# The last but one batch's ffn rows: scaled on ScalarE and GpSimd in place of VectorE

### What is the reference?

```python
x = x + attention(layernorm(x), wq, bq, wk, bk, wv, bv, wo, bo)   # rope, softmax
lhs = layernorm(x)
lhs_scale = max(|lhs|, axis=2) / 127        # one per token
rhs_scale = max(|rhs|, axis=0) / 127        # one per output channel
acc = int8(round(lhs / lhs_scale)) @ int8(round(rhs / rhs_scale))
x = x + acc * lhs_scale * rhs_scale
```

### Which lines change?

ScalarE reads batch 14's product from PSUM and multiplies each row by its `f_scale`, in halves, after its copies of `xqT`; it writes the same rows in `xnT`. GpSimd then multiplies each half by `rhs_scale` and adds the residual. VectorE's four scalings and its add are gone, and the sync engine waits for both halves before it stores the batch.

```diff
         def _(sp):
-            sp.wait_ge(next_final, 1)
+            sp.wait_ge(next_final, 2)
             sp.dma_start(out_tok[LAST - 1], ffn_rows(LAST - 1)[:, :, :]).then_inc(last_stored, 16)
...
         def _(pool):
...
+            for part in range(2):
+                two = slice(2 * part, 2 * part + 2)
+                pool.wait_ge(next_ffn_moved, part + 1)
+                nc.gpsimd.tensor_tensor(rows[:, two, :], rows[:, two, :], rhs_scale[:, :].unsqueeze(1).broadcast_to((P, 2, D)),
+                                        ALU.mult).then_inc(next_scaled, 1)
+                pool.wait_ge(next_scaled, part + 1)
+                nc.gpsimd.tensor_tensor(rows[:, two, :], residual(LAST - 1)[:, two, :], rows[:, two, :], ALU.add).then_inc(next_final, 1)
...
         def _(act):
...
                     last.then_inc(next_xqT, 1)
+                    for part in range(2):
+                        act.wait_ge(next_ffn, part + 1)
+                        for n in (2 * part, 2 * part + 1):
+                            last = nc.scalar.mul(ffn_rows(LAST - 1)[:, n, :], scores[0][:, part, n % 2 * D:(n % 2 + 1) * D],
+                                                 f_scale[:, n:n + 1])
+                        last.then_inc(next_ffn_moved, 1)
...
-            def move_next_ffn(half):
-                dve.wait_ge(next_ffn, half + 1)
-                for n in (2 * half, 2 * half + 1):
-                    last = nc.vector.scalar_tensor_tensor(
-                        out=ffn_rows(LAST - 1)[:, n, :], in0=scores[0][:, half, n % 2 * D:(n % 2 + 1) * D],
-                        scalar=f_scale[:, n:n + 1], in1=rhs_scale[:, :], op0=ALU.mult, op1=ALU.mult)
-                last.then_inc(next_ffn_moved, 1)
...
             shift_last(1)
-            move_next_ffn(0)
-            move_next_ffn(1)
             quantise_last(1)
-            dve.wait_ge(next_ffn_moved, 2)
-            nc.vector.tensor_tensor(ffn_rows(LAST - 1)[:, :, :], residual(LAST - 1)[:, :, :], ffn_rows(LAST - 1)[:, :, :],
-                                    ALU.add).then_inc(next_final, 1)
             finish_last(0)
             finish_last(1)
```

More of the change, by code:

```diff
@@ L318, in build @@
         next_ffn_moved = sem("next_ffn_moved")
+        next_scaled = sem("next_scaled")
         next_final = sem("next_final")
```

### What does the profiler show before the change?

One profiled execution on the slowest core, in us unless ns is written; L12 is line 12 of the kernel. 1 busy time (PEld: TensorE's weight loads), 2 busy tenths in 40 slices (PEclk: granted clock), 3 DMA queues, 4 the chain that ended last, 5 costly groups with the idle time before them and its releaser, 6 DMA issues.

```text
span 1095.1 us, 16576 instructions
## 1 busy us (share of the span) xinstructions
PE 1044.6 (95%) x5694; PEld 451.7 (41%) x5694; DVE 856.3 (78%) x1204; ACT 753.1 (69%) x1442; POOL 605.9 (55%) x648
## 2 busy tenths in 40 slices
PE   7579999999999999999999999999999999998986
PEld 5233333444444444444444444444444444432333
DVE  6596767788788878878887878788887888788756
ACT  2157777777677777777777777777777777776661
POOL 2271444739285574829567582947658293853141
PEclk9689999999999999999999999999999999999998
DMA  4312042323324243332324322341433233243011
GB/s 140 112 60 77 12 137 60 109 68 107 100 69 124 75 117 62 107 96 82 117 68 131 83 84 86 97 120 51 136 79 98 72 107 88 57 130 89 21 50 39
DMA packets 95078, 96.24 MB, mean 88 GB/s; under 512 B 15251, under 2 KB 90899, under 8 KB 94995
## 3 DMA queue, kind: packets, MB, share of 16 engines
q1 hardware_dynamic: 91682, 92.31, 29.4%
q10 hardware_dynamic: 3312, 2.89, 0.9%
HBM read 27.00 MB, written 8.88 MB: 33 GB/s over the span
## 4 chain that ended last, share of the span: by engine, by line
PE 88%; DVE 5%; DMA 2%; POOL 2%; ACT 1%; issue 1%; SPq 1%; DVEq 0%; POOLq 0%; ACTq 0%
PE y_acc L1197 22%; PE scoresT L1164 20%; PE scores L1179 19%; PE shared L1148 11%; PE shared L1139 10%; PE shared L1109 2%; DVE rowmax L872 1%; PE shared L1105 1%; PE shared L1132 1%; DMA yT<-recips 1%; PE scores L1252 1%; DMA xn<-in_L_attn_x_dram 1%; PE scores L1085 0%; ACT parts L585 0%; POOL xn L470 0%
## 5 line engine op out<-in xcount | busy, mean ns | idle before, releaser
L872 DVE TENSOR_REDUCE rowmax<-scores 128x2 f32<-128x1024 f32 x512 | 616.0, 1218 | 151.4 <-PE scores L1179 149.1
L640 ACT ACTIVATE probs<-scoresT 128x512 f32<-128x512 f32 x1024 | 595.8, 603 | 150.9 <-PE scoresT L1164 135.4
L1164 PE MATMUL scoresT<-q_stack,k_stack 98*128 98x512 bf16 x1024 | 389.3, 383 | 10.2 <-ACT probs L640 5.3
L1179 PE MATMUL scores<-k_stack,q_stack 96*128 96x512 bf16 x1024 | 307.9, 382 | 7.3 <-DVE rowmax L872 7.3
L1197 PE MATMUL y_acc<-probs,v_ones 128*17 128x512 f32 x2016 | 266.1, 600 | 0.0
L1164 PEld LDWEIGHTS scoresT<-q_stack,k_stack 98*128 98x128 bf16 x1024 | 98.4, 97 | 212.7 <-ACT probs L640 141.7
L1179 PEld LDWEIGHTS scores<-k_stack,q_stack 96*128 96x128 bf16 x1024 | 98.8, 99 | 113.2 <-DVE rowmax L872 18.0
L523 POOL TENSOR_TENSOR f<-x,f 128x1024 f32<-128x1024 f32 x14 | 33.4, 2386 | 154.6 <-DVE f L855 154.6
L624 ACT ACTIVATE qk<-shared,bqk 128x256 f32<-128x256 f32 x120 | 57.2, 477 | 76.7 <-PE shared L1139 76.7
L509 POOL TENSOR_SCALAR f<-f,f_inv 128x256 f32<-128x256 f32 x56 | 25.9, 482 | 119.4 <-DVE f_inv L940 119.4
L533 POOL TENSOR_TENSOR parts<-qk,cos_sb 128x512 f32<-128x512 f32 x30 | 50.2, 1673 | 54.5 <-ACT qk L624 54.5
(11 more groups left out here) (161 smaller groups left out, 951.7 us busy)
## 6 DMA issues: line engine op xcount, KB each, us to landing
q_stack<-parts SPq DMA_DIRECT2D x192, 128.0 KB
k_stack<-parts SPq DMA_DIRECT2D x186, 128.0 KB
xn<-in_L_attn_x_dram SPq DMA_DIRECT2D x16, 512.0 KB, 4.1
y_raw<-y_quad SPq DMA_DIRECT2D x120, 64.0 KB
yT<-recips SPq DMA_DIRECT2D x30, 256.0 KB
x<-in_L_attn_x_dram SPq DMA_DIRECT2D x15, 512.0 KB, 4.3
out_dram<-f SPq DMA_DIRECT2D x14, 512.0 KB, 5.2
q_stack<-maxparts SPq DMA_DIRECT2D x128, 4.0 KB, 2.6
```

What stands on the lines that cost most here:

```text
L640: nc.scalar.activation(probs[:, h % 8, kt, :], scoresT[kt % 2][:, :], ACT.Exp, scale=SCALE).then_inc(exp_done, 1)
L872: nc.vector.tensor_reduce(rowmax[:, g % 2, col:col + 2], scores[pair][:, :, :], AX.X, ALU.max).then_inc(rowmax_done, 1)
L1164: nc.tensor.matmul(scoresT[kt % 2][:, :], k_stack[:, b % 2, h, kt * P:(kt + 1) * P], q_stack[:, b % 2, h, :], start=True, stop=True).then_ ...
L1179: last = nc.tensor.matmul(scores[pair][:, u, :], q_stack[0:ROWS, b % 2, h, qt * P:(qt + 1) * P], k_stack[0:ROWS, b % 2, h, :], start=True, ...
```

### How fast was the old version?

| | |
|---|---|
| time, median of 3 (us) | 1095.83 (1094.44 to 1097.75) |
| the profiled execution's own time (us) | 1096.93 |
| its span (us) | 1095.1 |
| TensorE, VectorE, ScalarE, GpSimd busy | 95%, 78%, 69%, 55% |
| chain of waits over the whole span | TensorE 88%, VectorE 5% |
| batch 14's ffn matmuls in the tail (us from the start) | 1082.22 to 1083.27 |
| batch 14's scaling on VectorE | 1084.59 to 1086.24 |
| batch 14's residual add on VectorE | 1088.26 to 1089.48 |
| last VectorE pass | 1091.81 to 1092.50 |
| batch 14's store | issued from 1089.51, landed 3.0 after the issue |
| batch 15's stores | issued from 1091.02 and after 1092.50, 2.1 each |

### Did it help?

Change in run time: +0.29%.

The changed kernel took 1098.68 us (median of 20 runs, 1096.51 to 1101.10), the kernel before 1094.56 us in 20 runs beside it. The ratio is 1.0029, with a 95% interval of 1.0022 to 1.0037: the change costs about 3.2 us (2.4 to 4.1). The two medians lie 4.1 us apart, the two means (1095.24 and 1098.42) 3.2; the text goes by the ratio and its interval. The profiled execution has a span of 1096.9 us and ends 2.6 us after the last VectorE pass, as before (1095.1 - 1092.50 and 1096.9 - 1094.30).

A forecast was written before the change was run, and what follows sets the result against it. The prediction took VectorE to bound the tail, from the last batch's add to its last residual add. A gain of 0.5 us against waits of 1.1 us gave a 0.6 us cost: 1096.4 us, range 1094.7 to 1098.3.

The forecast's parts named there:

- within 0.3%: Whole kernel: the case that the time stays within 0.3% of the time before, chance 0.93.
- the sum of 0.6 us: In the tail: -0.5 us of gain plus 1.1 us of VectorE waits, a net cost under 0.1% of the time.
- The gain: VectorE's path in the tail: second half's max 0.2 to 0.4 us earlier, residual add about 0.2; together 0.4 to 0.6 us.
- GpSimd's place and length: Tail: four GpSimd passes of about 1.2 us each, from about 1083.8 to 1088.8, over VectorE's quantisation of the last batch.
- The waits: Last batch's quantisation: VectorE's rounding and possibly small passes wait two or three times, 0.3 to 1.2 us each, about 1.1 together.
- the small pass on two numbers: Last batch's quantisation: small VectorE passes on the statistics can possibly wait for GpSimd too, at 0.3 to 1.2 us each.
- strongest way to slower: Tail: shift, scale, rounding and final add each wait a whole GpSimd pass, over 4 us together, 1099.4 us; slower had 0.05.
- The mechanism: Tail: a VectorE pass beside GpSimd seems to wait until GpSimd's instruction ends; 0.90 us beside it, 0.42 without.

### Why was the prediction right in its mechanism and low in its size?

The prediction was 1096.4 us with 1094.7 to 1098.3, from a median before of 1095.83 and a cost of 0.6 us; measured were 1098.68 us and a cost of 3.2 us (ratio 1.0029, 1.0022 to 1.0037). The direction of the net was right. The time is above the range. The case "within 0.3%", given 0.93, is where the ratio lies, but by 0.01 point and with an interval that crosses the limit: the limit is wide beside the effect, and that it held is luck and says nothing for the sum of 0.6 us. The kernel before took 1094.56 us in the runs beside it, so the cost is read from the ratio and not from the distance to 1095.83.

**Main cause.** GpSimd's four new passes run while VectorE quantises the last batch, and three VectorE passes there wait until the GpSimd instruction under way has ended: the second rounding pass, the subtraction that makes the quantised rows, and the shift of the second half, 1.06, 1.01 and 1.07 us longer than before. With GpSimd's passes left out (batch 14's rows then lack `rhs_scale` and the residual) and all else of the change kept, they were back at their lengths, the stretch from batch 14's ffn matmuls to the last VectorE pass took 9.83 us (10.28 before the change, 12.98 after it), and the kernel took 0.9995 of the time before (0.9983 to 1.0008).

**The gain, right.** Forecast were 0.4 to 0.6 us: 0.2 to 0.4 from the scalings that held up the second half's max, about 0.2 from the residual add, since the matmul of the last ffn takes over as the bound. Measured were 0.33 and 0.14 us, and 0.45 together in the kernel without GpSimd's passes. ScalarE's four scalings took 1.57 us, 0.39 each and not 0.45 to 0.55, and delayed nothing: its next activation began 0.03 us after the shift it needs.

**GpSimd's place and length, right.** Forecast was work from 1.6 to 6.6 us after the start of batch 14's ffn matmuls at 1.2 us a pass. It ran from 1.57 to 6.92 us, at 1.26 a pass and once 1.45. Batch 14's store was to go out about a microsecond sooner and to free nothing. It freed nothing, the span ending 2.6 us after the last VectorE pass as before, but counted from the start of the ffn matmuls it went out only 0.3 us sooner (6.95 us and 7.29 before).

**The waits, mis-sized.** This is the step that failed: "two or three times at 0.3 to 1.2 us each, about 1.1 us in all on the path". They were three, all on the path, and 3.1 us together. No working is given for the 1.1: two to three waits of 0.3 to 1.2 us are 0.6 to 3.6 us, and only waits near the 0.48 us of the one row it read (0.90 - 0.42) come to 1.1. All three waits came out near the upper bound instead, and the traces show why. A VectorE pass that has waited for GpSimd's end releases its successor up to 0.3 us later, when GpSimd's next pass has just begun, so the successor waits for nearly all of that one. In the changed kernel subtraction and GpSimd's add began at 1084.34 and 1084.23, shift and GpSimd's next multiplication at 1085.70 and 1085.45. The two engines fell into step, and VectorE got one pass through per GpSimd pass. The row for the mechanism was at hand, a VectorE pass of 0.90 us beside GpSimd and 0.42 alone; what wasn't done is to carry it through the tail pass by pass. The prediction also left the small pass on two numbers as a possibility; the shift waited 1.07 us like the others. Its strongest way to slower had the shift, the scale, the rounding and the final add each wait for a whole GpSimd pass, over 4 us together, and 1099.4 us. The measured 3.1 us are nearer to that than to 1.1. Shift and rounding did wait so, and the subtraction in place of the scale, which ran before GpSimd's first pass; GpSimd had finished before the final adds (at 1088.24, the first add began at 1091.10).

**The mechanism, right and now narrower.** A VectorE pass waits for a GpSimd instruction, not for GpSimd's traffic: with the same data in passes half as long, the same three waits were 0.53, 0.40 and 0.53 us. And not every VectorE pass does. With the rounded rows kept in PSUM, rounding and subtraction took 0.87 and 0.69 us beside full GpSimd passes, and the kernel's cost fell to 0.09% (-0.01% to 0.20%); a max over one SBUF operand, written to SBUF, took 0.69 us beside GpSimd as alone. Those that waited had two SBUF operands (the shift, the residual adds when GpSimd was moved there) or were TENSOR_SCALAR passes from SBUF to SBUF (rounding, subtraction, the bound of the scale). The Trainium skill, "SBUF — State Buffer", section "SBUF: two separate sides", states this rule: VectorE and GpSimd share a pair of ports that is "an exclusive lock, not a bandwidth split", taken by whichever starts first for a whole instruction, and VectorE needs it with two SBUF inputs or in one of its 2-port modes. The traces agree in both kinds of pass. That the one-operand passes ran in such a mode isn't shown by itself; two roundings took 0.61 us and the subtraction 0.43 between SBUF tiles, and 0.87 and 0.69 with PSUM on one side, which fits it. The Trainium skill's "GPSIMD Engine Reference", section "Engine selection", also puts elementwise work of two inputs on VectorE, at about twice GpSimd's speed; the rows here have 1.26 us on GpSimd and 0.69 on VectorE for 512 elements a row.

**The rivals.** That ScalarE's extra scalings hold up the last batch is ruled out by the kernel without GpSimd's passes, which has all four scalings and none of the waits. That any VectorE use of SBUF suffers beside GpSimd is ruled out by the kernel with the rounded rows in PSUM, where the max (0.69 us) and a pair of roundings that read SBUF (0.88 us) ran wholly inside GpSimd passes and took no longer than elsewhere. Holding GpSimd back until after the quantisation cleared the quantisation of its waits (10.59 us to the last VectorE pass) but made the kernel 0.38% slower than before (0.25% to 0.51%), since batch 14's store could then be issued only at 1092.06 us, and batch 15's two stores queued behind it.

### What carries over to other kernels?

Before work is moved from VectorE to GpSimd to free VectorE, list the VectorE passes that will run beside it, and for each that has two SBUF operands, or is a TENSOR_SCALAR from SBUF to SBUF, however small, count a wait to the end of a GpSimd pass; where such passes follow one another beside GpSimd passes without a break, count nearly a full pass each (1.01 to 1.07 of 1.26 us here). Four GpSimd passes of 1.26 us cost the chain 3.1 us here, against 2.9 us of VectorE work that they and ScalarE took over, whose removal alone won only 0.5. Such waits hide in the durations of VectorE's rows: compare each pass with its twin elsewhere in the trace, as neither idle time nor the view of waits shows them.

### What did the runs show of the hardware?

- A pass over two numbers per partition waits for GpSimd as a long one does: 1.22 us in place of 0.15 (two operands from SBUF), 0.57 in place of 0.17 (one, from SBUF to SBUF).
- The wait goes both ways. GpSimd passes that met a VectorE pass of these kinds took 1.45 and 1.59 us in place of 1.26.
- Between two GpSimd instructions with no semaphore between them, VectorE gets its turn: cut into passes of 256 elements (about 0.73 us each), GpSimd let the waiting rounding pass in after the first, and it waited 0.53 us in place of 1.06.
